# A graph attention layer: half of the zero-row test moved to GpSimd, and the fetch of the turned probabilities issued a step later

## The diff under test

The zero-row test is made in two halves. GpSimd adds the two halves of each row of scores (12 rows of 64 sums on each partition). VectorE takes the largest absolute value of those sums, and a small operation takes the larger of that and of "the row's minimum isn't zero". This test of VectorE moves from the end of a step to the start of the next. The space aside in DRAM has three places instead of two, and ScalarE issues the fetch of a graph at the start of the next step rather than in the middle of this one. GpSimd makes h with the mean's negative, as before.

```diff
 # GpSimd
+            def halve_rows(graph):
+                pool.wait_ge(s_biased, quads * (graph + 1))
+                wait(pool, s_abs, graph)
+                of = scores[:, graph % 2, :, :, :].rearrange("p t j m -> p (t j) m")
+                nc.gpsimd.tensor_tensor(half_sums[:], of[:, :, 0:nodes // 2], of[:, :, nodes // 2:nodes],
+                                        ALU.add).then_inc(s_half_sums, 1)
...
                 if there(s + 6):
                     root_of_h(s + 6)
+                if there(s):
+                    halve_rows(s)
                 if there(s - 2):
                     add_bo(s - 2)
 # SyncE, put_aside
-                b = graph % 2
+                place = graph % ASIDE_RING
                 sp.wait_ge(s_turned, graph + 1)
-                wait(sp, s_moved[b], DMA * (graph // 2))
+                if there(graph - ASIDE_RING):
+                    sp.wait_ge(s_moved[(graph - ASIDE_RING) % 2], landed(graph - ASIDE_RING, 2))
 # ScalarE, step
                 if there(s - 1):
                     exponentials(s - 1, (11,))
+                if there(s - 3):
+                    fetch(s - 3)
                 if there(s - 4):
                     round_o(s)
...
                     exponentials(s, range(1, 7))
-                if there(s - 2):
-                    fetch(s - 2)
 # VectorE
     bias_scores, j == 0:
                     wait(dve, s_exp, graph - 1)
+                    wait(dve, s_half_sums, graph - 1)
...
             def zero_rows(graph):
-                of = scores[:, graph % 2, :, :, :].rearrange("p t j m -> p (t j) m")
-                dve.wait_ge(s_biased, quads * (graph + 1))
-                nc.vector.tensor_reduce(max_abs[:, graph % 2, :], of, AX_X, ALU.max,
+                dve.wait_ge(s_half_sums, graph + 1)
+                nc.vector.tensor_reduce(max_sum[:, graph % 2, :], half_sums[:], AX_X, ALU.max,
                                         apply_absolute_value=True).then_inc(s_abs, 1)
+
+            def largest(graph):
+                b = graph % 2
+                dve.wait_ge(s_abs, graph + 1)
+                nc.vector.scalar_tensor_tensor(
+                    out=max_abs[:, b, :], in0=minus_max[:, b, :, :].rearrange("p t j -> p (t j)"),
+                    scalar=0.0, in1=max_sum[:, b, :], op0=ALU.not_equal,
+                    op1=ALU.max).then_inc(s_largest, 1)
 # VectorE, factors and step
-                dve.wait_ge(s_abs, graph + 1)
+                dve.wait_ge(s_largest, graph + 1)
...
                 if there(s - 1):
+                    zero_rows(s - 1)
+                    largest(s - 1)
                     invert(s - 1)
...
                     make_out(s)
-                if there(s):
-                    zero_rows(s)
```

More of the change, by code:

```diff
@@ L18 @@
 V_RING = 8
+ASIDE_RING = 3
 EPS = 1e-5
@@ L100, in attention_layer @@
         minus_max = sb("minus_max", [2, tiles, quads])
+        half_sums = sb("half_sums", [HEADS, nodes // 2])
+        max_sum = sb("max_sum", [2, HEADS])
         max_abs = sb("max_abs", [2, HEADS])
@@ L114, in attention_layer @@
         aside = [nc.dram_tensor(f"aside{n}", [128, HEADS * nodes], F32, kind="Internal").ap()
-                 for n in range(2)]
+                 for n in range(ASIDE_RING)]
         ps_scores = [ctx.enter_context(nc.psum_tensor(f"ps_scores{j}", [128, 512], F32))
@@ L126, in attention_layer @@
         s_stored = [sem(f"s_stored{s}") for s in range(RING)]
-        s_aside = [sem(f"s_aside{s}") for s in range(2)]
+        s_aside = [sem(f"s_aside{s}") for s in range(ASIDE_RING)]
         s_moved = [sem(f"s_moved{s}") for s in range(2)]
@@ L132, in attention_layer @@
         s_small = sem("s_small")
+        s_half_sums = sem("s_half_sums")
         s_h = sem("s_h")
@@ L157, in attention_layer @@
         s_abs = sem("s_abs")
+        s_largest = sem("s_largest")
         s_inverse = sem("s_inverse")
@@ L194, in put_aside @@
             def put_aside(graph):
-                b = graph % 2
+                place = graph % ASIDE_RING
                 sp.wait_ge(s_turned, graph + 1)
-                wait(sp, s_moved[b], DMA * (graph // 2))
-                places = aside[b].rearrange("(j a) (i f) -> i a j f", j=squares, i=squares)
+                if there(graph - ASIDE_RING):
+                    sp.wait_ge(s_moved[(graph - ASIDE_RING) % 2], landed(graph - ASIDE_RING, 2))
+                places = aside[place].rearrange("(j a) (i f) -> i a j f", j=squares, i=squares)
                 for i in range(squares):
-                    sp.dma_start(places[i], turned[i * SQUARE:(i + 1) * SQUARE, b, :, :, :].rearrange(
-                        "a j h n -> a j (h n)")).then_inc(s_aside[b], DMA)
+                    sp.dma_start(places[i], turned[i * SQUARE:(i + 1) * SQUARE, graph % 2, :, :, :].rearrange(
+                        "a j h n -> a j (h n)")).then_inc(s_aside[place], DMA)
             def step(s):
@@ L503, in fetch @@
                 b = graph % 2
-                act.wait_ge(s_aside[b], squares * landed(graph, 2))
+                place = graph % ASIDE_RING
+                act.wait_ge(s_aside[place], squares * landed(graph, ASIDE_RING))
                 wait(act, s_av, graph - 1)
                 act.dma_start(attn_t[:, b, :, :, :].rearrange("p i h n -> p (i h n)"),
-                             aside[b]).then_inc(s_moved[b], DMA)
+                             aside[place]).then_inc(s_moved[b], DMA)
             def round_o(s):
@@ L609, in turn_squares @@
                 dve.wait_ge(s_attn, tiles * (graph + 1))
-                wait(dve, s_aside[b], squares * DMA * (graph // 2))
+                if there(graph - 2):
+                    dve.wait_ge(s_aside[(graph - 2) % ASIDE_RING], squares * landed(graph - 2, ASIDE_RING))
                 nc.vector.transpose(turned[:, b, :, :, :].rearrange("p j h n -> p h j n"),
```

## The program it belongs to

```python
h = maximum(layernorm(x), 0)
q, k = h @ Wq.T, h @ Wk.T            # per head, 32 channels
v = h @ Wv.T + bv
a = q @ k.T * 384**-0.5 + adj        # per head, 128 x 128
pad_mask = all(a == 0, axis=-1)      # a row of zeros gives probabilities of zero
a = nan_to_num(softmax(where(pad_mask, -inf, a)))
out = x + (a @ v) @ Wo.T + bo
```

## Where the time went without the edit

| | before |
|---|---|
| median of 3 runs | 1154.52 us (1151.03 to 1157.67) |
| profiled execution, its time | 1157.52 us |
| profiled execution, its span | 1155.7 us |
| granted TensorE clock, mean | 0.99 |
| busy: TensorE, VectorE | 1109.8 us (96%), 1047.6 us (91%) |
| busy: ScalarE, GpSimd | 887.5 us (77%), 828.7 us (72%) |
| DMA | 265.28 MB, mean 230 GB/s |

### Profiler output for the unedited kernel

The page is one execution under the profiler, slowest core; times in us unless marked ns, Lnnn a source line. Parts: engine busy times, 40 slices in busy tenths (PEclk is TensorE's granted clock), DMA queues, the critical chain, the costliest instruction groups (busy, mean ns, idle before and its releaser), DMA issues.

```text
span 1155.7 us, 37772 instructions
## 1 busy us (share of the span) xinstructions
PE 1109.8 (96%) x12288; PEld 1024.0 (89%) x12288; DVE 1047.6 (91%) x4228; ACT 887.5 (77%) x3845; POOL 828.7 (72%) x1161
## 2 busy tenths in 40 slices
PE   5799999999999999999999999999999999999985
PEld 4699998999998898999999999988989999999974
DVE  3898998999998999999999999998999999999893
ACT  3787777888887787888887877877877888888871
POOL 4576776777776776877777867867777777778661
PEclk9999999999999999999999999999999999999996
DMA  5367777778777767778777777777777777677775
GB/s 180 103 215 240 245 217 228 259 225 259 235 237 223 246 220 243 252 224 262 226 254 233 228 246 231 230 249 218 240 239 237 234 242 253 221 244 235 232 211 169
DMA packets 149539, 265.28 MB, mean 230 GB/s; under 512 B 16480, under 2 KB 132960, under 8 KB 149344
## 3 DMA queue, kind: packets, MB, share of 16 engines
q1 hardware_dynamic: 130912, 162.19, 43.9%
q10 hardware_dynamic: 18432, 100.67, 28.0%
HBM read 136.97 MB, written 125.83 MB: 227 GB/s over the span
## 4 chain that ended last, share of the span: by engine, by line
PE 56%; DVE 14%; ACT 9%; DMA 9%; issue 5%; SPq 5%; ACTq 1%; POOL 1%; POOLq 0%; DVEq 0%
PE ps_turn L347 42%; DMA aside<-turned 9%; ACT probs L495 7%; DVE scores L595 7%; PE ps_scores L395 6%; PE ps_turn L410 5%; SPq L201 3%; DVE turned L612 3%; PE ps_turn L360 3%; ACT qk_t L472 2%; DVE o_lo L634 2%; DVE out_rows L644 1%; SPq L182 1%; DMA x_in<-in_x 1%; ACTq L507 1%
## 5 line engine op out<-in xcount | busy, mean ns | idle before, releaser
L495 ACT ACTIVATE probs<-scores,minus_max 128x128 f32<-128x128 f32 x1536 | 597.7, 394 | 127.8 <-DVE minus_max L595 127.8
L276 POOL TENSOR_TENSOR probs<-probs,factor 128x512 f32<-128x512 f32 x384 | 389.3, 1042 | 290.4 <-DVE factor L627 285.1
L595 DVE CUSTOM_DVE_ANT_0 scores<-ps_scores,adj_in 128x128 f32<-128x128 f32 x1536 | 333.5, 286 | 4.6 <-PE ps_scores L395 4.5
L495 ACT ACTIVATION_READ_ACCUMULATOR probs<-scores,minus_max 128x1 f32 x1536 | 295.5, 192 | 0.0
L612 DVE STREAM_TRANSPOSE turned<-probs 128x1536 f32<-128x1536 f32 x128 | 226.5, 1769 | 2.7 <-POOL probs L276 2.7
L604 DVE TENSOR_REDUCE max_abs<-scores 128x12 f32<-128x1536 f32 x128 | 221.7, 1732 | 0.0
L472 ACT ACTIVATE qk_t<-ps_turn 128x256 f32<-128x256 f32 x384 | 142.2, 370 | 41.4 <-DMA aside<-turned 23.8
L347 PE MATMUL ps_turn<-h_hi,w_q_hi 128*128 128x256 f32 x576 | 168.7, 293 | 4.8 <-DVE h_lo L582 4.3
L347 PE MATMUL ps_turn<-h_hi,w_k_hi 128*128 128x256 f32 x576 | 167.5, 291 | 5.2 <-DVE h_lo L582 4.9
L347 PE MATMUL ps_turn<-h_hi,w_q_lo 128*128 128x256 f32 x576 | 162.5, 282 | 0.0
L347 PE MATMUL ps_turn<-h_lo,w_q_hi 128*128 128x256 f32 x576 | 162.5, 282 | 0.0
(11 more groups left out here) (50 smaller groups left out, 2359.4 us busy)
## 6 DMA issues: line engine op xcount, KB each, us to landing
aside<-turned SPq DMA_DIRECT2D x512, 192.0 KB, 3.9
attn_t<-aside ACTq DMA_DIRECT2D x128, 768.0 KB, 4.8
x_in<-in_x SPq DMA_DIRECT2D x128, 192.0 KB, 4.5
out_rows_dram<-out_rows SPq DMA_DIRECT2D x128, 192.0 KB, 3.9
adj_in<-in_adj SPq DMA_DIRECT2D x128, 64.0 KB, 3.6
w_q<-in_L_gnn_Wq SPq DMA_DIRECT2D x1, 576.0 KB, 6.5
w_k<-in_L_gnn_Wk SPq DMA_DIRECT2D x1, 576.0 KB, 7.6
w_v<-in_L_gnn_Wv SPq DMA_DIRECT2D x1, 576.0 KB, 8.6
```

Source lines behind the costliest of these rows:

```text
L276: nc.gpsimd.tensor_tensor(probs[:, b, of, :], probs[:, b, of, :], factor[:, b, of].unsqueeze(2).to_broadcast([128, quads, nodes]), ALU.mul ...
L495: last = nc.scalar.activation(probs[:, b, h, :], scores[:, b, h // quads, h % quads, :], ACT.Exp, scale=-1.0, bias=minus_max[:, b, h // qu ...
L595: last = nc.vector.tensor_tensor_reduce(out=scores[:, graph % 2, t, j, :], in0=ps_scores[j][:, t * nodes:(t + 1) * nodes], in1=adj_in[:, p ...
```

## Expected

The prediction took TensorE, at 8.49 us a graph, as the bound; GpSimd's 6.45 + 1.85 = 8.30 us fitted below it and VectorE's gain lay off the path, so no change was likeliest: 1153 us, between 1144 and 1174 us.

## Timing with the edit

The kernel now needs 3.9% more time.

The changed kernel took 1197.48 us (1196.43 to 1198.52, 4 runs) against 1154.87 us before: a ratio of 1.0388, 95% interval 1.0354 to 1.0423. It is slower by 42.6 us, and outside the predicted range of 1144 to 1174 us.

The account below looks back on a forecast made before the run.

Parts of the forecast that it names:

- A 12-element operation that should cost what the one on factors does, some 0.15 us.: On VectorE: the added small operation was priced like the existing operation on factors, some 0.15 us.
- The factors should come as before.: On VectorE, for GpSimd's normalising: the factors were expected no later than before, so no added time.
- The premise: On GpSimd and ScalarE: the halved rows are ready before the last exponential of the graph.
- GpSimd's busy time, 8.30 us: On GpSimd, per graph: 6.45 us already taken plus 1.85 us for the sum of the halves.
- The sum of the halves at 1.85 us: On GpSimd: adding halves, 768 elements of two full operands, estimated at 1.85 us from one operation's times at two lengths.
- the other side: On GpSimd: strided rows make the sum 2.25 us, GpSimd needs 8.70 us a graph and bounds; slower had chance 0.25.
- the 27 us: Whole kernel: loss if GpSimd became the bound, 0.21 us x 128, giving 1181 us.
- VectorE gains about 0.7 us.: On VectorE, per graph: 1.733 us reduction replaced by about 0.87 us and some 0.15 us, saving about 0.7 us.
- TensorE sets the pace: In the steady part: TensorE bounds the kernel at 8.49 us a graph, with VectorE and GpSimd keeping up behind.
- the room of 0.19 us: On GpSimd, per graph: its 8.30 us lies 0.19 us below TensorE's 8.49, so the added work fits, barely.
- One window of waits: On TensorE: over 400 us in the middle it waited 1.7 us, 0.4%, all the middle could give back.
- The later fetch, dismissed as off the path: On ScalarE: it spares some waiting for the store aside, but ScalarE doesn't set the pace.

## Review

### Why the prediction was wrong

The change made the kernel slower by 42.6 us (1197.48 against 1154.87 us) where no change was forecast. The main cause: VectorE's new operation on 12 elements, which takes the larger of the largest sum and of "the minimum isn't zero", reads two tensors in SBUF and waited for GpSimd's addition of v's bias to end. It took 0.93 us instead of 0.17, in a loop between the two engines (GpSimd normalises the probabilities and adds the halves of the scores, VectorE makes from them the factors for the next normalising) that then needed 8.95 us a step, where the kernel before had averaged 8.61. With that operation reading one tensor and all else of the change in place (the comparison with the minima left out), the kernel took 1145.54 us, 0.9959 of before (1150.41 us, timed anew beside it).

- **"A 12-element operation that should cost what the one on factors does, some 0.15 us."** This is the term that failed. The size was right for the operation alone: 0.17 us in all 128 steps when GpSimd's addition of v's bias was moved out from beside it. But the row on the factors was a price at a time when GpSimd waited for exactly that operation. The new one was put where GpSimd was adding. With this operation alone issued behind the inverse and the statistics, about 0.6 us later, it took 0.29 us and ended once more within 0.03 us of that addition, and the kernel took 1156.68 us, 1.0065 of before.
- The Trainium skill, "SBUF — State Buffer", in "Who interferes with whom" and "SBUF: two separate sides", has one of VectorE's two read ports shared with GpSimd: an operation with two SBUF inputs and a GpSimd operation that reads SBUF exclude each other, and the later one waits for the whole of the earlier. The traces agree: 0.93, 0.29 and 0.17 us for the same 12 elements, by what GpSimd had left to do.
- **"The factors should come as before."** They came later, and the prediction hadn't summed the chain through them. The premise held: in the step looked at, the halves were ready at 610.71 us, ahead of the end of the last exponential at 611.73. But VectorE's two operations on them, which stand ahead of the inverse in its order, ended at 612.66. The prediction compared GpSimd's busy time, 8.30 us, with the step, and took the rest as slack. The chain is GpSimd's normalising and the small operations ahead of the halves, 4.45 us, the halves, 1.85 us, and VectorE's way from the halves to the factors. Without the wait it is about 1.9 us for the last part, so 8.2 us; with it 2.65 us, so 8.95 us. GpSimd still idled 0.73 us of each step, and was on the path all the same. That v's bias, moved ahead of the halves, gave 1221.51 us with a step of 9.15 us shows the loop as the bound: the wait was gone and GpSimd's load was the same.
- **The sum of the halves at 1.85 us** held: 1.855 us. The way in which the time was to end on the other side, a dearer sum on GpSimd, didn't come about; the 27 us given for it are not what was measured.
- **"VectorE gains about 0.7 us."** It lost: the reduction went from 1.733 to 0.953 us, and the new operation took 0.933, so its busy time rose from 1047.6 to 1059.2 us.
- **"TensorE sets the pace" at 8.49 us.** That was one step near the middle of the kernel before, whose steps ran from 8.23 to 10.01 us between 400 and 800 us; their mean over the long middle was 8.61 us. As steps of 8.23 us occur, 8.49 us isn't the least that TensorE needs, and the room of 0.19 us above GpSimd's 8.30 us hung on the step chosen. One window of waits didn't show what the slower steps cost. The later fetch, dismissed as off the path, is worth 0.5 to 1% in the changed kernel: with the fetch alone put back, the kernel took 1203.63 us instead of 1197.48, or 1.0494 (1.0441 to 1.0547) of before instead of 1.0388 (1.0354 to 1.0423). How much of the last 0.4% in the kernel with the one-tensor operation comes from the fetch and how much from VectorE's lighter test was not separated.

### What to carry to other kernels

Where work is handed from one engine to another and the result comes back, sum the round trip, not each engine's busy time: an engine with 0.73 us of idle time in each step can be the path. And in these runs a tiny VectorE operation with two tensors in SBUF cost about what GpSimd had left of its addition when it started; put such a one where GpSimd is idle, behind work that can run beside GpSimd, or give it one operand. Here the order of three operations was worth some 37 us (1.0388 against 1.0065 of before).

### What the runs showed of the hardware that was not expected

- One 12-element VectorE operation with two SBUF tensors took 0.17 us with GpSimd idle and 0.93 us when GpSimd's addition of 384 elements (1.00 us) had just begun.
- VectorE's operations with only one tensor in SBUF were not held up beside GpSimd's work: the reduction of 768 elements took 930 to 954 ns in all 128 steps, the addition of a PSUM and an SBUF tensor (the output rows) 517 to 558 ns, the remainder of h, of the 12-element operation's own kind but with one of its two tensors in PSUM, 551 to 558 ns in all 128, and a 12-element reduction of one tensor 165 to 169 ns.
- Half the elements took 0.953 us instead of 1.733 in the reduction: 0.780 us for 768 elements, which leaves some 0.17 us that don't depend on the count (an estimate from these two lengths).
